# Two cores share a sequence at token 576: half tiles in pairs of quads, and a feed-forward in three slots

### What is the reference?

```python
x = x + layernorm(linear_attention(layernorm(x)))          # 4 x 1024 x 128
y = layernorm(x)
for i in range(6):
    # shift_tokens: the upper 64 features come from the token before
    # attention: 16 heads of 64, q and k normalized, scaled, rotated;
    # windows of 32 tokens: a query sees itself and the 32 keys before it
    y = attn_layer(shift_tokens(y), Wqkv[i], q_scale[i], k_scale[i], Wo[i]) + y
    # feed-forward: layer norm, 128 -> 2 x 341, a * gelu(gate), 341 -> 128
    y = ffn_layer(shift_tokens(y), ln_g[i], ln_b[i], W1[i], b1[i], W2[i], b2[i]) + y
return x + layernorm(y)
```

### Which lines change?

The second core now starts at the token that gives both cores whole halves of tiles: the first gives out 576 tokens, the second 448, and both overlap by 192 (`SEAM`, `HALO`). In layers 0 and 1 the first tile is computed whole; in layers 2 to 5 (numbered from 0) only the latter 64 of its tokens are. These are worked on as pairs: one unit holds 64 tokens of one quad in partitions 0 to 63 and the same 64 tokens of the next quad in 64 to 127. In layers 0 and 2 an extra unit ahead of the first (`EARLY`) makes only the keys and values of the 32 tokens before, all four quads at once. The units of a layer number 21, 20, 19, 18, 18, 18: 114 in all. Keys and values have their own copies for the three kinds. Rotary tables for the half tile and the early blocks are added, and the outer block's output is computed for 6 tiles in place of 5.

The feed-forward of a chunk is arranged anew: tokens, statistics and normalizing in one slot, back to features, scaling, the first two up-projections and GELUs in the next, the third up-projection, gating, down-projection and residual in the third. ScalarE keeps the outputs in two of those slots, VectorE in all others. The steps of the epilogue come one slot earlier against the last unit, partly two.

```diff
-HALO = DEPTH * (WIN + 2)
-TAIL = L - HALO
-HEAD = S - TAIL
-SEAM = L - HEAD
+SEAM = 64
+HEAD = L - SEAM
+TAIL = S - HEAD
+HALO = L - TAIL
...
+def layer_units(l):
+
+    if l == 0:
+        units = [(EARLY, -WIN, 0)]
+    elif l == 2:
+        units = [(EARLY, GQ - WIN, 0)]
+    else:
+        units = []
+    if l < 2:
+        units += [(TILE, 0, j) for j in range(QUADS)]
+    else:
+        units += [(PAIR, 0, j) for j in range(0, QUADS, 2)]
+    return units + [(TILE, t, j) for t in range(1, TILES) for j in range(QUADS)]
+
+
+class Unit:
+
+    def __init__(self, l, m, kind, t, j):
+        self.l, self.m, self.kind, self.t, self.j = l, m, kind, t, j
+        self.quads = (j,) if kind == TILE else (j, j + 1) if kind == PAIR else tuple(range(QUADS))
+        self.rows = P // len(self.quads)
+        self.first = t if kind == EARLY else t * P + P - self.rows
...
-    1, 2, 2, 3, 4, 4, 5, 5, 6, 6, 7, 7, 8)
+    1, 2, 2, 3, 4, 4, 5, 5, 6, 6, 7, 7, 7)
...
-        SCALAR_O = (0, 1, 2)
+        SCALAR_O = (-1, 0)
...
-        LOCAL = [range(0, 1), range(1, TILES)]
+        LOCAL = [range(0, 2), range(2, IN_TILES)]
...
-            def project(dst, l, t, j, columns):
-
-                return pe.matmul(dst, X[:, WIN + t * P:WIN + (t + 1) * P],
-                                 wqkv[:, l % 2, j, columns].rearrange("p a n -> p (a n)"), start=True, stop=True)
+            def project(dst, u, columns):
+
+                one = ALL[u]
+                for g, j in enumerate(one.quads):
+                    last = pe.matmul(dst[g * one.rows:(g + 1) * one.rows],
+                                     X[:, WIN + one.first:WIN + one.first + one.rows],
+                                     wqkv[:, one.l % 2, j, columns].rearrange("p a n -> p (a n)"),
+                                     start=True, stop=True)
+                return last
...
                     wait(pe, rot_done, u)
-                    project(QK_PS[:], l, t, j, slice(0, 2)).then_inc(proj_done, 1)
-                if (f := chunk(n, 3)) is not None:
-                    up(f, 1)
-                if (f := chunk(n, 4)) is not None:
-                    down(f)
-                if n < UNITS and (f := chunk(n, 2)) is not None:
+                    project(QK_PS[:], u, slice(0, 2)).then_inc(proj_done, 1)
+                if (f := chunk(n, 0)) is not None:
+                    to_tokens(f)
+                if (f := chunk(n, 1)) is not None:
                     to_features(f)
...
+                if (f := chunk(n, 2)) is not None:
+                    up(f, 2)
...
-                if n < UNITS and (f := chunk(n, 3)) is not None:
-                    up(f, 2)
+                if (f := chunk(n, 1)) is not None:
+                    up(f, 0)
+                    up(f, 1)
+                if (f := chunk(n, 2)) is not None:
+                    down(f)
...
-                if n >= UNITS and (f := chunk(n, 3)) is not None:
-                    up(f, 2)
-                if (f := chunk(n, 0)) is not None:
-                    to_tokens(f)
...
-                if (f := chunk(n, 2)) is not None:
-                    up(f, 0)
```

On VectorE, gating and residual now stand in one slot, and on ScalarE the first two GELUs close the slot before it:

```diff
-                if (f := chunk(n, 3)) is not None:
+                sum_squares(n)
+                if (f := chunk(n, 2)) is not None:
                     gated(f, 0)
-                    if unit(n, Y_LAG) == UNITS - 1:
-                        write_y(UNITS - 1)
                     gated(f, 1)
...
+                if (f := chunk(n, 2)) is not None:
+                    gated(f, 2)
...
+                if (f := chunk(n, 2)) is not None:
+                    residual(f)
...
-                if chunk(n, 3) is None:
-                    keep_v(n)
+                keep_v(n)
+                if (f := chunk(n, 1)) is not None:
+                    gelu(f, 0)
+                    gelu(f, 1)
```

### What does the profiler show before the change?

One profiled execution on the slowest core, in us unless ns is written; L12 is line 12 of the kernel. 1 busy time (PEld: TensorE's weight loads), 2 busy tenths in 40 slices (PEclk: granted clock), 3 DMA queues, 4 the chain that ended last, 5 costly groups with the idle time before them and its releaser, 6 DMA issues.

```text
span 648.7 us, 18264 instructions; the slowest of 8 cores (645.0 to 648.7 us)
## 1 busy us (share of the span) xinstructions
PE 596.9 (92%) x6240; PEld 443.9 (68%) x6240; DVE 539.2 (83%) x2136; ACT 534.7 (82%) x1623; POOL 510.3 (79%) x642
## 2 busy tenths in 40 slices
PE   5747989999999999999999999999999999999984
PEld 4514767777777777777767777777767777777763
DVE  2477979888899898899888899888899898898735
ACT  1316868988998989998989999989989989999871
POOL 1038979799889799889788889798889798889711
PEclk8859989999999999999999999999999999999996
DMA  6701221251211251211351311351211321111100
GB/s 177 207 9 38 68 56 51 71 147 39 69 54 45 66 148 49 63 51 50 70 137 50 75 38 49 73 146 40 74 40 50 70 52 37 45 45 43 42 17 21
DMA packets 60240, 43.35 MB, mean 67 GB/s; under 512 B 16118, under 2 KB 59252, under 8 KB 60148
## 3 DMA queue, kind: packets, MB, share of 16 engines
q1 hardware_dynamic: 60148, 42.18, 25.0%
HBM read 18.23 MB, written 0.33 MB: 29 GB/s over the span
## 4 chain that ended last, share of the span: by engine, by line
PE 48%; DVE 22%; ACT 20%; issue 4%; DMA 3%; SPq 1%; POOL 1%; POOLq 0%; ACTq 0%; DVEq 0%
PE bank L899 19%; ACT probs L829 9%; DVE rot_memory L628 7%; PE bank L928 5%; PE bank L1049 5%; PE bank L1014 5%; PE bank L987 4%; PE bank L1000 4%; PE bank L1035 4%; DVE sumsq L559 3%; ACT square L783 3%; ACT L829 2%; DVE scores L581 2%; DVE rot_memory L619 2%; DMA vs_memory<-raw_memory 1%
## 5 line engine op out<-in xcount | busy, mean ns | idle before, releaser
L899 PE MATMUL bank<-wqkv,X 128*128 128x512 f32 x480 | 218.1, 537 | 21.3 <-DVE rot_memory L628 17.1
L829 ACT ACTIVATE probs<-scores,nbias,rnorm 128x96 f32<-128x96 f32 x480 | 217.8, 462 | 0.8 <-DVE nbias L601 0.6
L693 POOL TENSOR_TENSOR rnorm<-sumsq,half_neg 128x8 f32<-128x8 f32 x120 | 202.8, 1690 | 10.0
L628 DVE TENSOR_TENSOR rot_memory<-bank,tables 128x512 f32<-128x512 f32 x240 | 153.8, 682 | 0.9
L669 POOL TENSOR_TENSOR probs<-probs,rsum 128x384 f32<-128x384 f32 x120 | 102.2, 851 | 49.9 <-DVE rsum L564 49.8
L783 ACT ACTIVATE square<-bank 128x512 f32<-128x512 f32 x120 | 71.4, 595 | 54.2 <-PE bank L899 54.2
L899 PEld LDWEIGHTS bank<-wqkv,X 128*128 128x128 f32 x480 | 74.8, 192 | 50.3 <-issue 19.1
L559 DVE TENSOR_REDUCE sumsq<-square 128x8 f32<-128x512 f32 x120 | 81.8, 682 | 19.0 <-ACT square L783 15.7
L682 POOL TENSOR_TENSOR rot_memory<-rot_memory 128x256 f32<-128x256 f32 x120 | 88.7, 739 | 10.6 <-DVE rot_memory L628 10.6
L829 ACT ACTIVATION_READ_ACCUMULATOR probs<-scores,nbias,rnorm 128x1 f32 x480 | 93.7, 195 | 0.0
L581 DVE CUSTOM_DVE_ANT_0 scores<-bank,masks 128x96 f32<-128x96 f32 x480 | 91.5, 246 | 1.7 <-PE bank L1014 1.7
(11 more groups left out here) (92 smaller groups left out, 797.9 us busy)
## 6 DMA issues: line engine op xcount, KB each, us to landing
vs_memory<-raw_memory SPq DMA_DIRECT2D x120, 96.0 KB, 2.1
wqkv<-in_Wqkv SPq DMA_DIRECT2D x24, 384.0 KB, 5.7
vs_memory<-raw_memory SPq DMA_DIRECT2D x120, 64.0 KB, 2.0
wo<-in_Wo SPq DMA_DIRECT2D x6, 512.0 KB, 5.0
vs_memory<-raw_memory SPq DMA_DIRECT2D x96, 32.0 KB, 1.9
w<-in_W SPq DMA_DIRECT2D x6, 341.0 KB
w<-in_W SPq DMA_DIRECT2D x6, 128.0 KB
vs_memory<-blank SPq DMA_DIRECT2D x24, 32.0 KB, 1.9
```

Source lines behind the costliest of these rows:

```text
L628: last = dve.tensor_tensor(rot[:, r, :, side], heads[:, :, side].broadcast_to([P, 2, QH, DH]), tables[:, l % 2, t, side, :, None, :].broad ...
L693: pool.tensor_tensor(rnorm[:, u % NORM_RING, :], sumsq[:, r, 1, :], half_neg[:, 0:2 * QH], ALU.pow).then_inc(rnorm_done, 1)
L829: last = act.activation(probs[:, u % PROB_RING, h, :], scores[:, u % SCORE_RING, h, :], ACT.Exp, bias=nbias[:, u % SCORE_RING, h:h + 1], s ...
L899: return pe.matmul(dst, X[:, WIN + t * P:WIN + (t + 1) * P], wqkv[:, l % 2, j, columns].rearrange("p a n -> p (a n)"), start=True, stop=True)
```

### What were the times without the change?

| quantity | value |
|---|---|
| time, median of 3 runs | 663.93 us (657.93 to 664.46) |
| the profiled execution: time, span of its slowest core | 650.48 us, 648.7 us |
| spans of the 8 cores | 645.0 to 648.7 us |
| TensorE matmul busy | 596.9 us (92%) |
| TensorE weight load busy | 443.9 us (68%) |
| VectorE busy | 539.2 us (83%) |
| ScalarE busy | 534.7 us (82%) |
| GpSimd busy | 510.3 us (79%) |
| chain that ended last, by engine | TensorE 48%, VectorE 22%, ScalarE 20% |
| longest wait of TensorE's matmuls on one line | 17.1 us, for VectorE's rotation (line 628) |

### What happened to the run time?

Run time went up by 1.2%.

The change made the kernel slower: the ratio of the time after to the time before is 1.0124 (95% interval 1.0081 to 1.0167). After the change the median is 659.12 us (658.50 to 659.95, 4 runs). The kernel before takes about 650 us when all its cores have a like granted clock (five runs from 649.06 to 650.83 us, at 0.966 to 0.976) and 663 to 664 us when two cores have 0.933 to 0.939 (two runs); the ratio leaves the latter out, and with them lies the 663.93 us from which the prediction started, for which no clocks are on record.

What follows compares the result with a forecast made beforehand. The prediction took TensorE to bound the loop over slots. Its terms, 31 + 3 - 4 - 4 - 1, made 25 us less, 639 us from 663.9; it predicted 638 us, range 624 to 652.

Steps and rivals of the forecast that it cites:

- Six units less, with the halved feed-forward of the first tile: Loop over slots: six units save 26 us, keys-and-values-only units and halved first tile 3 and 2, together 31 us.
- the narrow projections at little more than a whole: TensorE's projections: two halves cost little more than one whole; eight pairs and two early units add some 4 us.
- The feed-forward crowded into three slots: Loop: up, GELU, gating and down chained across engines, charged 0.25 us for each of 18 chunks, about 4 us.
- The way to the other side that was named: Loop: non-overlapping narrow projections 20 us, TensorE's chunk waits 18 us; ends near 672 us; slower by over 1%: 0.08.
- The prologue at 1 us more: Start of the kernel: the prologue normalizes one tile more, costing 1 us.
- the epilogue 3 us shorter: End of the kernel: the epilogue is a slot shorter, saving 3 us.

### Why the prediction missed

The forecast was 25 us less than before, from a base of 663.9 us. Measured were 659.12 us against about 650, 1.2% more, an outcome (slower by over 1%) to which the forecast gave a chance of 0.08. The base was 14 us too high: the profiled run of the same kernel had taken 650.48 us. On that base the same sum would have given 625 us, so the sum itself missed by 34 us. By the spans, 21.5 of them arose in the loop over slots (23 us less were forecast, 1.5 less measured), 10 at the end and under 2 at the start.

**The main cause.** The feed-forward of each chunk (the one or two tiles that it works on at a time), pressed from five slots into three, costs in the loop what the six units save there, and the longer end makes the kernel slower. A kernel with the new order and 120 whole units took 695.28 us, against 650.3 before and 659.12 with the split: the split saves 36 us, the rest of the change costs 45. Of the 45, the loop is 31.5 us, by the time from ScalarE's first squares (one instruction in each slot with a projection) to its last: 598.8 us against 567.3. With 11 of the 18 chunks put back on five slots the kernel with the split took 642.36 us, ratio 0.9867 to the kernel before. With the last two chunks as well the ratio is 0.9764, of which about 3.4 us are luck (the last section).

**Six units less, with the halved feed-forward of the first tile, and the narrow projections at little more than a whole.** Right, and on the cautious side: 31 us minus 4 were forecast, 36 measured, 33 of them in the loop by the median of eight cores. The price of a unit was read from a slot of 4.39 us beside a chunk; plain slots take 4.11. The 36 us hold for the new order, where a layer of 20 units takes 101.7 us and not 95.75; against the old order the split was not measured alone. A matmul with 64 tokens as weights occupied 269 ns and one with 32 tokens 188, where one with 128 took 576. The Trainium skill, page "TensorE: Matmul & The Clock Gate", section "Part 3: Packing small matmuls — row/col tiling", says that matmuls in different column groups of the array run at the same time and gives 2.38 times the speed for three groups of 32 columns; this trace agrees in kind, with 4 x 188 ns in place of 4 x 576 for four groups, 3.06 times.

**The feed-forward crowded into three slots, at 0.25 us for each of 18 chunks, 4 us in all.** This is the step that failed: in its place stand 31.5 us in the loop. Layer 1, the same work in both kernels, took 101.68 us in place of 95.75, about 2 us for each chunk: eight times the charge. The forecast argued that TensorE was 97 to 98% busy and so a new order had little idle time to win there. It did not turn that round: a loop in which TensorE is busy for 98%, VectorE for 90% and ScalarE for 91% of a layer has hardly any slack, and a piece of work moved to another slot can push that slot past the limit of some engine while another idles. The five-slot order kept TensorE idle for 0.45 us of a chunk's 25.51; in the three-slot order it is 2.21 of 27.79. In the second slot TensorE has 6.4 us of work and VectorE only 4.3; in the third VectorE does the sum of squares, three gatings and the rotation between ScalarE's squares and TensorE's next projection. With the chunk back on five slots it took 25.61 us, and TensorE idled for 0.73.

**Where inside.** Two parts of the loss can be named, and one wait that was none. First, in the third slot two gatings stand behind the sum of squares, for which VectorE idles 0.55 us; with the gatings ahead of it that slot fell from 7.03 to 6.48 us and the ratio from 1.0124 to 1.0004, about 8 us. TensorE's wait of 0.69 us ahead of the down-projection, by contrast, gives nothing back when it is removed: with the down-projection at the end of the slot, the slot fell to 6.26 us and the next rose from 4.11 to 5.15. Second, most of the plain slots ahead of a chunk of layer 1 take 4.29 us in place of 4.11; there GpSimd's instructions stand back to back, and the one that floors the sums (`sumsq<-sumsq`) takes 0.41 us in place of 0.24. One such slot before and one after the change (start, us, line, op):

```profile
135.93 0.24 POOL L691 TENSOR_SCALAR sumsq<-sumsq 128x8 f32<-128x8 f32 x1
136.25 1.68 POOL L693 TENSOR_TENSOR rnorm<-sumsq,half_neg 128x8 f32<-128x8 f32 x1
```

```profile
206.67 0.41 POOL L776 TENSOR_SCALAR sumsq<-sumsq 128x8 f32<-128x8 f32 x1
207.16 1.67 POOL L778 TENSOR_TENSOR rnorm<-sumsq,half_neg 128x8 f32<-128x8 f32 x1
```

The long ones go with what VectorE does beside them. In the 55 units of the changed kernel's trace in which VectorE was not in its rotation addition (`rot_memory<-rot_memory`, line 697) when the floor started, the floor took 0.23 or 0.24 us; in the other 59 it took 0.24 to 0.51. No run moved the one against the other, so this stays a reading. With eleven chunks spread out again most of layer 1's plain slots are at 4.11 to 4.13 us, while some of the later layers stay at 4.24 to 4.28. The rest of the loss in the loop was not taken apart.

**The way to the other side that was named** (narrow projections that don't overlap, 20 us, and TensorE waiting 1 us in each chunk for GELU and gating, 18 us) was wrong in its first half and right in kind but too small in its second: what the chunks lost in the loop, 31.5 us in place of the 18, nearly cancelled the 33 that the split saved there, and the end did the rest.

**The prologue at 1 us more and the epilogue 3 us shorter.** Both missed. The first squares started 2.6 us later, and from the last squares to the end it took 50.6 us in place of 43.4. Of these 7.2 us more, TensorE's busy time is 2.4 (32.60 us in place of 30.20) and its idle time 4.8. The granted clock is 0.79 over this stretch in place of 0.87. The first eight matmuls of the up-projections there, before and after the change:

```profile
628.46 1.89 PE L928 MATMUL bank<-fxn,w 128*128 128x256 f32 x8
```

```profile
627.89 3.78 PE L1013 MATMUL bank<-fxn,w 128*128 128x256 f32 x8 [1.13 <-ACT fxn L841]
```

The windows around them, before the first wait and during the eight matmuls after the change (columns: length, busy us of TensorE, its weight loads, VectorE, ScalarE and GpSimd, then granted clock, DMA share, GB/s):

```profile
622.00:625.00 3.00, 1.28 (x20) 1.02 (x20) 1.34 (x8) 2.43 (x9) 1.48 (x2) 1.00 0.00 0
627.80:631.60 3.80, 3.71 (x9) 2.97 (x10) 0.00 (x0) 2.87 (x6) 0.00 (x0) 0.50 0.00 0
```

The same eight matmuls take twice as long, at a granted clock of 0.50, after waits of 1.94 and 1.13 us for VectorE and ScalarE; before the change, after a wait of 0.73 us, they ran at 1.00. Putting the last two chunks on five slots brought 2.9 us of the 7.2 back and left the mean clock as it was without that step (0.85), and 3.3 us more than before the change remain, all of it waiting, whose cause stays open.

### What carries over to other kernels?

In a software pipeline whose engines are all 88 to 98% busy, as in a layer here, a new placement of the same work is a change with a price of its own; read that price from slots that hold the same work, and don't charge it from the waits of the old order, which was what kept them short. Fewer units pay at least what a plain slot takes (36 us were measured where six such slots are 25), and narrow weights in separate column groups can cost no more than one whole matmul, but what has to be rearranged to get them must be costed slot by slot on each engine: the sum of every engine's work in the fullest slot, and which instructions stand between squares, rotation and the next projection. A wait that ends when something is moved may only have gone next door: add up the neighbouring slots before calling it won. And where the median of the runs (663.93 us here) and the profiled run (650.48) lie 13 us apart, find out which of them is the base before forecasting.

### What did the runs show that was not expected?

One slot of layer 0 costs up to 4.7 us more than its neighbours on the slowest core, by a late load. On that core it took 7.80 us in the kernel before, 5.97 after, 8.80 with whole units alone, 8.41 with eleven chunks back and 4.11 with the last two chunks back too. It is a matter of the core more than of the kernel: over the eight cores of one execution it took 4.98 to 7.80 us before and 4.11 to 7.87 after the change, and with whole units alone up to 11.30. The waits of that slot in the kernel before (total, times, longest):

```profile
DVE tables L419 <- DMA scales<-in_k_scale: 2.6, 1, 2.6
PE bank L1000 <- DVE oT L552: 1.9, 1, 1.9
```

And TensorE's timeline behind them:

```profile
87.26 0.63 PE L1000 MATMUL bank<-ident,rot_memory 128*128 128x128 f32 x4 [1.87 <-DVE oT L552]
87.94 0.92 PE L1014 MATMUL bank<-qk_sb 64*64 64x96 f32 x16
88.79 1.22 PE L899 MATMUL bank<-wqkv,X 128*128 128x256 f32 x2
```

VectorE wants the next layer's scales for its tables 2.6 us before they land, TensorE stands for 1.9 us, and its clock falls: it is 0.97 from 86 to 88 us, 0.50 from 88 to 90 and 0.67 from 90 to 92. The mean granted clock of that slot is 0.78, and the values' projection takes 1.22 us in place of 0.70, at the lower of its two levels. The Trainium skill, page "TensorE: Matmul & The Clock Gate", section "Part 1: The HAM clock gate (the "warmup" mystery)", gives 1.2 and 2.4 GHz for the two levels; the 3.78 and 1.89 us above agree with the factor of two. On core 4 of the kernel before, on core 3 of the changed one (7.87 us) and on core 6 of the one with eleven chunks back the wait for the scales was 2.6, 2.7 and 3.3 us; on core 2 of the kernel with the last two chunks back too, whose slot took 4.11 us, there was none. Since the time of a kernel is that of its slowest core, a load that lands late or in time makes a difference of 3.4 us between the two last-named kernels, whose loops are otherwise the same up to the last chunks.
